# The first layer's scan: bank of y begun by TensorE and copied out by ScalarE, next piece prepared at earlier steps

## What was changed

The two banks of y are begun by TensorE before the first sum: in the first two directions with a diagonal of the skip weights times u, in the other two with the identity times the y that the opposite direction has left. ScalarE then copies the banks out at step 5 of the next piece; VectorE did this with a multiply and add, or an add, at step 4. TensorE sums the first product of a piece one step later, together with the second. In TensorE's order the rows of B stand ahead of the turning back, and in ScalarE's order the shared-bank copies ahead of the turned multiplies, which get a lead of 4 steps for 3. The next piece's delta rows move from position 4.5 to 1.5, its softplus from step 5 to 2, its sum and product by u from step 10 to 7.

```diff
--- before.py
+++ after.py
@@ -228,6 +228,7 @@
         dt_b = sb("dt_b", [C, DIRS])
         ds = sb("ds", [C, DIRS])
         ds_sum = sb("ds_sum", [C, 2])
+        ds_diag = sb("ds_diag", [C, 2, C])
         a_neg = sb("a_neg", [C, DIRS * N])
         eps = sb("eps", [C, 1])
 
@@ -288,7 +289,7 @@
             return pad[:, i * ROWS + dy:i * ROWS + dy + ROWS, dx:dx + W]
 
 
-        st = Stage(nc, "l0w", ["loaded", "prep", "comb"])
+        st = Stage(nc, "l0w", ["loaded", "prep", "comb", "ds_summed"])
         loads = [(ident, A["ident"]), (gavg, A["gavg"]), (centre64, A["centre64"]), (avg64, A["avg64"]),
                  (centre128, A["centre128"]), (avg128, A["avg128"]), (ut[0:6 * N, :], A["select"]),
                  (taps, A["l0_taps"]), (vecs, A["l0_vecs"]), (in_x, A["l0_in_x"]), (in_z, A["l0_in_z"]), (out_w, A["l0_out_w"]),
@@ -325,7 +326,10 @@
                 for m in range(6):
                     dve.tensor_tensor(cv_w[:, m, :], in_x[:, :], cv_taps[:, m * C:(m + 1) * C], ALU.mult)
                 dve.tensor_copy(select[:, :, :].rearrange("p a b -> p (a b)"), ut[0:6 * N, 0:N * C])
-                dve.tensor_tensor(ds_sum[:, :], ds[:, 0:2], ds[:, 2:4], ALU.add)
+                dve.tensor_tensor(ds_sum[:, :], ds[:, 0:2], ds[:, 2:4], ALU.add).then_inc(st["ds_summed"], 1)
+                dve.wait_ge(st["ds_summed"], 1)
+                for k in range(2):
+                    dve.tensor_scalar(ds_diag[:, k, :], ident[:, :], ds_sum[:, k:k + 1], None, ALU.mult)
                 dve.wait_ge(st["comb"], 1)
                 dve.tensor_copy(dt_comb[:, :, :].rearrange("p k c -> p (k c)"), banks[:, 0, :])
                 dve.wait_ge(st["prep"], 1)
@@ -662,12 +666,12 @@
             ON_POOL = (1, 7, 12)
             ON_DVE = N - len(ON_POOL) - TURNED
             FETCH = 4
-            V_AT = 4.5
+            V_AT = 1.5
             T_AT = 13.5
-            LEAD = 3
-            SOFT_AT = 5
-            SUM_AT = 10
-            KEEP_AT = 4
+            LEAD = 4
+            SOFT_AT = 2
+            SUM_AT = 7
+            KEEP_AT = 5
             AHEAD = 3
             LAG = 4
 
@@ -704,6 +708,10 @@
 
             def ordered(x, g):
                 return x[:, ::-1] if pieces[g][0] >= 2 else x
+
+            def kept_y(g):
+                k, at = pieces[g]
+                return (y_row if k % 2 == 0 else y_col)[:, at:at + T]
 
             def decay_of(s):
                 return da_sb if on_turn(s) else flat(da_ps[s % 2])
@@ -812,25 +820,41 @@
                                 pe.wait_ge(split_loaded[n // N % 2], 48 * (n // N // 2 + 1))
                             spread_b(n)
 
+                    def begin_y(g):
+
+                        k = pieces[g][0]
+                        if g >= 1:
+                            pe.wait_ge(st["y_kept"], g)
+                        for j in range(2):
+                            if k < 2:
+                                pe.matmul(y_ps[:, j, :], ds_diag[:, k, :], src(g, j * BANK, BANK),
+                                          start=True, stop=False)
+                            else:
+                                pe.matmul(y_ps[:, j, :], ident[:, :], kept_y(g)[:, half_of(j)],
+                                          start=True, stop=False)
+
                     def sum_y(s):
                         g, n = s // N, s % N
+                        if n == 0:
+                            begin_y(g)
                         pe.wait_ge(st["prod_done"], s + 1)
-                        if n == 0 and g >= 1:
-                            pe.wait_ge(st["y_kept"], g)
                         for j in range(2):
                             last = pe.matmul(y_ps[:, j, :], ident[:, :], prod[:, s % PROD_BUFS, half_of(j)],
-                                             start=(n == 0), stop=(n == N - 1))
+                                             start=False, stop=(n == N - 1))
                         last.then_inc(st["y_done"], 1)
 
                     delta_rows(0)
                     for at in turns_between(-N, 1):
                         take(at)
                     for s in range(S + LAG):
+                        for at in turns_between(s + 1, s + 2):
+                            take(at)
                         if s + 1 < S and on_turn(s + 1):
                             turn_back(s + 1)
-                        for at in turns_between(s + 1, s + 2):
-                            take(at)
-                        if s >= LAG:
+                        n = (s - LAG) % N
+                        if s >= LAG and n == 1:
+                            sum_y(s - LAG - 1)
+                        if s >= LAG and n != 0:
                             sum_y(s - LAG)
 
                 @block.scalar
@@ -876,6 +900,10 @@
                         act.wait_ge(st["scan_done"], s + 1)
                         act.activation(carry[:, s % N:s % N + 1], hs[:, s % 3, end:end + 1], ACT.Copy)\
                            .then_inc(st["carried"], 1)
+
+                    def keep_y(g):
+                        act.wait_ge(st["y_done"], N * (g + 1))
+                        act.activation(kept_y(g), flat(y_ps), ACT.Copy).then_inc(st["y_kept"], 1)
 
                     def keep_du_t(g):
                         act.wait_ge(st["du_turned"], g + 1)
@@ -918,15 +946,18 @@
                             decay(s + 1)
                         if s >= 1:
                             carry_on(s - 1)
+                        if n == KEEP_AT and g >= 1:
+                            keep_y(g - 1)
+                        for at in turns_between(s + 1, s + 2):
+                            take(at)
                         if s + LEAD - 1 < S and on_turn(s + LEAD - 1):
                             times_b_t(s + LEAD - 1, 1)
-                        for at in turns_between(s + 1, s + 2):
-                            take(at)
                         if s + LEAD < S and on_turn(s + LEAD):
                             times_b_t(s + LEAD, 0)
                         if g + 1 < G and 0 <= n - SOFT_AT < len(soft):
                             soft[n - SOFT_AT](g + 1)
                     carry_on(S - 1)
+                    keep_y(G - 1)
 
                 @block.vector
                 def _(dve):
@@ -945,17 +976,6 @@
                         dve.tensor_tensor(dbu_of(s), du[:, g % 2, :], flat(b_ps), ALU.mult)\
                            .then_inc(st["dbu_done"], 1)
 
-                    def keep_y(g):
-
-                        k, at = pieces[g]
-                        y = (y_row if k % 2 == 0 else y_col)[:, at:at + T]
-                        dve.wait_ge(st["y_done"], N * (g + 1))
-                        if k < 2:
-                            dve.scalar_tensor_tensor(y, src(g), ds_sum[:, k:k + 1], flat(y_ps), ALU.mult, ALU.add)\
-                               .then_inc(st["y_kept"], 1)
-                        else:
-                            dve.tensor_tensor(y, y, flat(y_ps), ALU.add).then_inc(st["y_kept"], 1)
-
                     soft_sum(0)
                     dve.wait_ge(st["delta_done"], 1)
                     dve.tensor_tensor(du[:, 0, :], delta[:, 0, :], src(0), ALU.mult).then_inc(st["du_done"], 1)
@@ -964,8 +984,6 @@
                         g, n = s // N, s % N
                         if s + 1 < S and on_dve(s + 1):
                             times_b(s + 1)
-                        if n == KEEP_AT and g >= 1:
-                            keep_y(g - 1)
                         dve.wait_ge(st["da_done"], s + 1)
                         if on_pool(s):
                             dve.wait_ge(st["dbu_pool_done"], pool_until[s])
@@ -985,7 +1003,6 @@
                            .then_inc(st["scan_done"], 1)
                         if g + 1 < G and n == SUM_AT:
                             soft_sum(g + 1)
-                    keep_y(G - 1)
 
                 @block.gpsimd
                 def _(pool):
```

## The program it belongs to

```python
def step(h, inp):
    u_t, d_t, B_t, C_t = inp
    dA = jnp.exp(d_t[..., None] * A)
    h = dA * h + (d_t * u_t)[..., None] * B_t[:, :, None, :]
    return (h, jnp.einsum('bkdn,bkn->bkd', h, C_t))
_, ys = lax.scan(step, h0, (uT, dT, BT, CT))
return jnp.moveaxis(ys, 0, -1) + Dp[None, :, :, None] * u
...
y = out_y[:, 0] + inv_y[:, 0] + wh_y + invwh_y
```

## Baseline

| what | value |
|---|---|
| profiled execution, its own time | 12820.35 us |
| span of its trace | 12818.7 us |
| busy: TensorE, VectorE, ScalarE, GpSimd | 9904.8, 8768.4, 6361.1, 7260.2 us |
| steps of the scan in the kernel (L1010, one product each) | 2048 |
| one scan (L982, with carry) | 2332 ns |
| stretch 194 to 1000 us, in the first scan: busy TensorE, VectorE, ScalarE, GpSimd of 806 us | 620.21, 698.95, 530.37, 692.69 us |
| granted TensorE clock in that stretch | 0.92 |

### Its profile

How to read it: one execution, slowest core, us unless ns; L and a number is a source line. 1 busy time by engine, 2 the same in 40 slices (tenths; PEclk the granted TensorE clock), 3 DMA queues, 4 the chain that set the end, 5 groups by cost and what they waited for, 6 DMA issues and landing times. The chain is left out here.

```text
span 12818.7 us, 126883 instructions
## 1 busy us (share of the span) xinstructions
PE 9904.8 (77%) x40424; PEld 5096.2 (40%) x40424; DVE 8768.4 (68%) x6646; ACT 6361.1 (50%) x12240; POOL 7260.2 (57%) x3732
## 2 busy tenths in 40 slices
PE   6777776777777677777677777767788878886997
PEld 3333333333333233333333333322333333336997
DVE  5886887788688588688868868865565757572112
ACT  4665664566566366566546656655533334340000
POOL 3884884688588288588648848830063736360000
PEclk8998998899899899889889989988898989898998
DMA  3553553455355355355435535520132222221001
GB/s 119 186 186 140 186 185 130 165 186 184 142 186 184 108 184 187 139 183 188 168 122 189 186 136 189 184 104 26 37 95 79 89 83 87 82 77 41 2 1 54
DMA packets 519460, 1665.81 MB, mean 130 GB/s; under 512 B 72976, under 2 KB 110832, under 8 KB 517368
## 3 DMA queue, kind: packets, MB, share of 16 engines
q1 hardware_dynamic: 463448, 1505.83, 33.8%
q0 software_dynamic: 55296, 151.07, 3.9%
HBM read 1542.11 MB, written 114.31 MB: 129 GB/s over the span
## 5 line engine op out<-in xcount | busy, mean ns | idle before, releaser
L1010 POOL TENSOR_TENSOR s_prod<-s_hs,s_cs 128x1024 f32<-128x1024 f32 x2048 | 4795.2, 2360 | 947.6 <-PE p_banks L821 700.0
L821 PE MATMUL p_banks<-s_prod,s_ident 128*128 128x512 f32 x8192 | 3902.7, 613 | 14.9 <-DVE s_pad_y L954 5.1
L871 ACT ACTIVATE p_banks<-s_work,s_a_neg 128x1024 f32<-128x1024 f32 x1408 | 1570.5, 1115 | 1621.6 <-DVE s_hs L982 1606.2
L821 PEld LDWEIGHTS p_banks<-s_prod,s_ident 128*128 128x128 f32 x8192 | 1606.4, 200 | 1659.1 <-issue 1503.4
L1697 POOL DMA_INDIRECT s_corners<-corner_table,s_index x1152 | 1200.0, 1042 | 1835.4 <-issue 1183.3
L982 DVE TENSOR_TENSOR_SCAN s_hs<-p_banks,s_carry,s_dbu 128x1024 f32<-128x1024 f32 x768 | 1778.0, 2332 | 0.3
L945 DVE TENSOR_TENSOR s_dbu<-s_work,p_banks 128x1024 f32<-128x1024 f32 x1024 | 1228.1, 1199 | 735.3 <-PE p_banks L767 735.2
L893 ACT ACTIVATE s_gate<-s_gate,s_b_cols 128x128 f32<-128x128 f32 x5120 | 1616.2, 386 | 0.3
L1002 POOL TENSOR_TENSOR s_dbu_pool<-s_dbu_pool,s_work 128x1024 f32<-128x1024 f32 x384 | 1021.4, 2660 | 765.8 <-DVE s_work L961 765.8
L785 PE MATMUL p_banks<-s_ident,s_gate 128*128 128x128 f32 x5120 | 757.8, 296 | 779.5 <-ACT s_gate L893 559.9
L785 PEld LDWEIGHTS p_banks<-s_ident,s_gate 128*128 128x128 f32 x5120 | 631.8, 153 | 1248.8 <-ACT s_gate L893 836.5
(11 more groups left out here) (254 smaller groups left out, 12457.8 us busy)
## 6 DMA issues: line engine op xcount, KB each, us to landing
s_cs<-bc_rows SPq DMA_DIRECT2D x2048, 512.0 KB, 3.8
s_dbu_pool<-bc_rows SPq DMA_DIRECT2D x384, 512.0 KB, 4.8
s_split<-bc_parts SPq DMA_DIRECT2D x384, 64.0 KB, 3.2
s_x<-x_after_layer SPq DMA_DIRECT2D x48, 512.0 KB, 5.9
s_corners<-corner_table,s_index POOLq DMA_INDIRECT x1152
corner_table<-s_corners SPq DMA_DIRECT2D x8, 2178.0 KB
s_u<-x SPq DMA_DIRECT2D x32, 512.0 KB, 6.1
gate_kept<-s_gate SPq DMA_DIRECT2D x32, 512.0 KB, 2.6
```

Of the source, the lines that this page charges most:

```text
L821: last = pe.matmul(y_ps[:, j, :], ident[:, :], prod[:, s % PROD_BUFS, half_of(j)], start=(n == 0), stop=(n == N - 1))
L871: act.activation(decay_of(s), delta[:, g % 2, :], ACT.Exp, scale=a_neg[:, k * N + n:k * N + n + 1]).then_inc(st["da_done"], 1)
L1010: pool.tensor_tensor(prod[:, s % PROD_BUFS, :], hs[:, s % 3, :], cs[:, s % C_BUFS, :], ALU.mult)\
```

## A guess before measuring

The prediction took the scan stage as bound by VectorE, GpSimd close behind. Per piece 55.1 - 8.9 + 5.1 + 2.3 = 53.6 us, so 128 pieces save 190 us: 12630 us, range 12440 to 12830.

## Measured

Run time went up by 3.2%.

The changed kernel took 13233.2 us (median of 4 runs, 13229.31 to 13237.66) against 12822.44 us for the kernel before on the same chip: a ratio of 1.0318, 95% interval 1.0305 to 1.0331. That is 411 us, or 3.2 us for each of the 128 pieces, slower. Of the seven runs of the kernel before that four of the experiments share, one took 14000.58 us at a granted clock of 0.707, for 0.898 to 0.900 in the others, and it is left out of their median, 12820.33 us.

A forecast was written before the change was run, and what follows sets the result against it.

The forecast's parts named there:

- the earlier preparation frees TensorE and VectorE: Before VectorE's multiplies by B: delta * u made three steps sooner is no longer late for TensorE, removing 6.0 us per piece.
- the new stall and where it sits: At scan 7: VectorE waits for GpSimd's input of step 7, held up through ScalarE's copy of y at step 5.
- the size of that stall: From the end of scan 4 to scan 7: 10.9 us of links against 5.9 us of VectorE work, a 5.1 us stall.
- ScalarE's other work and GpSimd's load: ScalarE's soft steps and turned multiplies before the copy, and GpSimd's nearly 48 us load without a wait: 2.3 us more per piece.
- the softplus sum: On VectorE in the next piece's preparation: its move was given no cost of its own, 0 us per piece.
- emptying y and its wait: On VectorE: emptying y costs 1.28 us and a wait of 1.59 us per piece, both leaving its path.
- The strongest way to the other side: At scan 7: ScalarE two steps behind, stall 8 us, GpSimd cannot catch up, piece 56 us, kernel 12935 us; slower: chance 0.14.

## Afterwards

### Why the prediction was wrong

A piece is 16 steps of the scan stage. Scan 4 is VectorE's recurrence of a piece's step 4, counted from 0, and product 4 GpSimd's product of its state with C.

**The main cause.** The change hands the emptying of the two banks of y from VectorE to ScalarE and puts the copy behind scan 4. Until it is done TensorE can't begin the next y nor sum product 0 into it, GpSimd can't write product 4, whose buffer product 0 still holds, so it can't make the input of step 7 either, and VectorE stood 8.75 us per piece at the scans that take such an input, where it had stood 0.07 (1.0 / 234 x 16). With the handover undone and all the rest kept, the kernel took 12173.5 us, 5.1% less than before; with the copy moved from step 5 to step 4 it took 12622.9 us; with a fifth buffer of products, so that product 4 need not wait, 12392.6 us; against 13233.2 us for the change as it is.

**Right: the earlier preparation frees TensorE and VectorE.** The prediction took 6.0 us per piece off VectorE's waits before the multiplies by B. They fell to 0.4 us, and with this part of the change alone a piece took 5.1 us less ((12820.3 - 12173.5) / 128).

**Right: the new stall and where it sits.** The chain was named link by link: decay, copy, beginning, first sum, product 4, input of step 7, scan 7. In the trace the stall of 8.71 us stands before scan 7, released by that input.

**Wrong: the size of that stall.** This step failed. The prediction summed the links to 10.9 us from the end of scan 4 to scan 7, a stall of 5.1 us, and put 2.3 us on top for ScalarE's other work and GpSimd's load. In the trace the chain takes 14.3 us (554.17 to 568.49). ScalarE came to the decay 1.06 us late, because the last softplus step, moved ahead by the same change, now stood before it; that lies within the 2.3 us. The beginning took 3.78 us for 1.88, and 2.56 us passed from its end to product 4 for 1.88, together 2.6 us. For this slowdown the prediction had no term: TensorE had nothing to do for 4.27 us while it waited, and the granted clock in the beginning was 0.50, the lower of its two levels. Both 1.88 us were read at 422.00 us in the kernel before, where the granted clock was 1.00; behind the very wait that the change makes, they do not hold. With the matmuls that begin the banks left out, the kernel took 12910.0 us, 2.5 us per piece less.

The kernel before shows the same behind a pause of its own, 15 us ahead of the row that was read (the granted clock was 0.50 from 405.54 to 407.50 us, and the sum took 2.68 us for the 1.88 of the later row):

```profile
405.54 1.94 PE L774 MATMUL p_banks<-s_ident,s_work 128*128 128x128 f32 x8 [5.40 <-POOL s_work L994]
...
407.27 2.68 PE L821 MATMUL p_banks<-s_prod,s_ident 128*128 128x512 f32 x4
```

The Trainium skill ("TensorE: Matmul & The Clock Gate", section "What's actually happening") says that the low clock is the default state and that activity releases it. The windows of the kernel after agree: a granted clock of 0.72 while TensorE idled, 0.50 in the beginning, 1.00 after the first sum.

**Missed: the softplus sum.** It was taken to move from step 10 to step 7 at its old price. There it starts beside GpSimd's products, which come in an unbroken row after the stall, and it took 3.35 us for 1.45, on VectorE's path. In the kernel with five buffers, where GpSimd was waiting at that moment, the same instruction at the same step took 1.22 us. The stall is not all of it: with the handover undone and the sum still at step 7 it took 2.79 us.

```profile
626.69 7.94 POOL L1027 TENSOR_TENSOR s_prod<-s_hs,s_cs 128x1024 f32<-128x1024 f32 x3
...
629.09 3.33 DVE L966 SCALAR_TENSOR_TENSOR s_work<-s_work 128x1024 f32<-128x1024 f32 x1
```

The Trainium skill ("SBUF — State Buffer", section "Who interferes with whom") says that a VectorE instruction with two inputs in SBUF contends with a GpSimd instruction that reads SBUF, and that the order of issue decides which of them blocks. The traces agree: both inputs of the softplus sum lie in SBUF, and the three products beside it took 7.94 us together where another three took 7.02. In the kernel before, the sum began ahead of GpSimd's input of step 12, and there it was GpSimd that took longer, 3.32 us for a median of 2.36. Such inputs are a part of the mean of 2.69 us that the prediction took for the input of step 7, which ran 2.35 us in the kernel after.

```profile
397.21 1.35 DVE L935 SCALAR_TENSOR_TENSOR s_work<-s_work 128x1024 f32<-128x1024 f32 x1
...
397.45 3.32 POOL L1002 TENSOR_TENSOR s_dbu_pool<-s_dbu_pool,s_work 128x1024 f32<-128x1024 f32 x1
```

**The account per piece,** for VectorE in the stretch 194 to 1000 us:

| term | predicted | measured |
|---|---|---|
| waits before the multiplies by B | -6.0 | -5.6 (5.98 to 0.39) |
| emptying y and its wait | -2.9 | -2.7 (17.5 us busy, 21.7 us waiting, per 14.6 pieces) |
| wait for GpSimd's input | +5.1 | +8.7 |
| wait for decays, behind ScalarE's order | in the 2.3 | +0.5 |
| softplus sum | 0 | +1.9 |
| other load, ScalarE's delay with it | +2.3 | 1.06 us of ScalarE's delay, in the +8.7 |
| sum | -1.5 | +2.8; the pieces show 58.1 - 55.1 = +3.0 |

The strongest way to the other side that the prediction gave, a stall of 8 us and a piece of 56 us, came near in its numbers (8.75 and 58.1 us, 1.9 of them from the softplus sum) and not in its reason. It had ScalarE two steps behind when it comes to the copy; in the trace the copy began at 556.36 us, while VectorE was in scan 5, and the clock gave more than ScalarE's delay (2.6 us for 1.06).

**The parts don't add up.** The handover alone cost 359 us on the old preparation, and 13233.2 - 12173.5 = 1060 us on the new one. On the old one the copy had no softplus step before it, TensorE idled 1.68 us and began the banks in 1.98 us, and the stall was 4.5 us per piece. The earlier preparation fills the steps in which ScalarE has to make the handover. It also takes work from TensorE there: with the handover alone the delta rows of the next piece ran at 607.88 us, 6.7 us before the beginning, and with the whole change TensorE has no work from the turning back of step 5 to the beginning, 4.27 us.

Open stays how much of the 8.75 us is ScalarE's order and how much the step at which the copy stands: moving the copy changes both at once (4.8 us per piece). It was not tried with the softplus steps put behind the copy. The step is not all: with the emptying at step 4 in both and the earlier preparation kept, VectorE's own emptying gave 12173.5 us and the handover 12622.9 us.

### What to carry to other kernels

Work that is moved from the busiest engine to a less busy one still has to arrive on time: before moving the emptying of an accumulator, follow who waits for it, through the ring of buffers, back to the engine that was to be relieved. Price each link of that chain as it runs after a wait, not as it runs in a full stream. And where a change has a part that shifts work earlier and one that hands a job over, try each alone: here the first was worth 647 us alone, and the second took 1060 us on top of it.

### What was not expected of the hardware

- Behind a TensorE pause of 4.27 us in every piece, two matmuls of 512 columns in float32 (four records in the trace) took 3.78 us for 1.88, at a granted clock of 0.50.
- Shorter pauses can cost too: with the copy at step 4 TensorE paused 1.25 and 1.03 us, the granted clock of the beginning was 0.57, and it took 3.42 us in one piece; the median matmul record there took 697 ns. With the handover alone TensorE paused 1.68 us, the granted clock stayed at 1.00 in the beginning shown, and the median record took 592 ns. The length of the last pause alone does not tell.
- One VectorE instruction with two SBUF inputs (the softplus sum) took 1.22 us on average with GpSimd waiting and 3.35 us with GpSimd in a row of products.
